# Mean squares of queries and keys: one wide square and a sum by heads, in place of three squares with running sums

## What was changed

ScalarE takes one square over the 384 columns of queries and key into `rb`, without running sums. VectorE sums `rb` by heads into `ss` as the first operation of its rope products, and signals this with a new semaphore `sq_sum`; GpSimd's mean squares wait for that in place of ScalarE's signal, and the second rope product, which overwrites `rb`, waits for it too.

```diff
--- before.py
+++ after.py
@@ -453,6 +453,7 @@
         misc_free = signal("misc_free", len(MISC))
         qkv_mm = signal("qkv_mm", 2 * U0)
         qkv_act = signal("qkv_act", 2 * U0)
+        sq_sum = signal("sq_sum", 2 * U0)
         rope_mul = signal("rope_mul", 2 * U0)
         rope_sum = signal("rope_sum", 2 * U0)
         qk_rstd = signal("qk_rstd", 2 * U0)
@@ -981,10 +982,8 @@
 
                     wait(qkv_mm, 2 * e + t + 1)
                     nc.scalar.activation(vh0[:, e % 4, t, :], bank[t][:, 3 * P:4 * P], ACT.Copy, scale=1.0 / WS)
-                    for k in range(3):
-                        last = nc.scalar.activation(rb[:, t, k, :], bank[t][:, k * P:(k + 1) * P], ACT.Square,
-                                                    accum_out=ss[:, 3 * t + k:3 * t + k + 1])
-                    last.then_inc(qkv_act.handle, 1)
+                    nc.scalar.activation(rb[:, t].rearrange("p k h -> p (k h)"), bank[t][:, 0:3 * P],
+                                         ACT.Square).then_inc(qkv_act.handle, 1)
 
                 def key_norm(e, t):
                     wait(rope_sum, 2 * e + t + 1)
@@ -1129,7 +1128,7 @@
                     for t in ts:
 
                         k3 = slice(3 * t, 3 * t + 3)
-                        wait(qkv_act, 2 * u + t + 1)
+                        wait(sq_sum, 2 * u + t + 1)
                         pool.sem_inc(passed_pool, 1)
                         link(nc.gpsimd.tensor_scalar(ms[:, k3], ss[:, k3], 1.0 / (HD * WS * WS), 1e-6,
                                                      ALU.mult, ALU.add))
@@ -1219,12 +1218,16 @@
                 def rope_products(e, t):
 
                     wait(qkv_act, 2 * e + t + 1)
+                    dve.sem_inc(passed_dve, 1)
+                    nc.vector.tensor_reduce(ss[:, 3 * t:3 * t + 3], rb[:, t], AX.X, ALU.add)\
+                        .then_inc(sq_sum.handle, 1)
                     nc.vector.scalar_tensor_tensor(out=vl0[:, e % 4, t, :], in0=bank[t][:, 3 * P:4 * P],
                                                    scalar=1.0 / WS, in1=vh0[:, e % 4, t, :],
                                                    op0=ALU.mult, op1=ALU.subtract)
                     src = bank[t][:, 0:3 * P].rearrange("p (k h) -> p k h", k=3)
                     nc.vector.tensor_tensor(ra[:, t], src, ropec[:, t], ALU.mult)
                     swapped = src.rearrange("p k (j i) -> p k j i", j=2)[:, :, ::-1, :]
+                    wait(sq_sum, 2 * e + t + 1)
                     nc.vector.tensor_tensor(rb[:, t].rearrange("p k (j i) -> p k j i", j=2), swapped,
                                             ropes[:, t].rearrange("p k (j i) -> p k j i", j=2), ALU.mult)\
                         .then_inc(rope_mul.handle, 1)
```

## The computation

```python
def rms_norm(x, scale):
    var = jnp.mean(jnp.square(x), axis=-1, keepdims=True)
    return x * jax.lax.rsqrt(var + EPS) * scale

q = jnp.einsum('btd,ndh->btnh', x, q_kernel)
kv = jnp.einsum('bsd,ckdh->cbskh', x, kv_kernel)
k, v = (kv[0], kv[1])
q = apply_rope(rms_norm(q, q_norm_scale), positions)
k = apply_rope(rms_norm(k, k_norm_scale), positions)
logits = jnp.einsum('btkgh,bskh->bkgts', qg * ATTN_SCALE, k)
probs = jax.nn.softmax(jnp.where(mask, logits, finfo.min), axis=-1)
enc = jnp.einsum('bkgts,bskh->btkgh', probs, v)
```

## The kernel as it stood

| quantity | before |
|---|---|
| median of 3 runs (lowest, highest) | 3238.66 us (3238.3, 3246.78) |
| the profiled execution: its time, its span | 3241.18 us, 3239.4 us |
| mean granted TensorE clock | 0.882 |
| busy over the span: TensorE, VectorE, ScalarE, GpSimd | 88%, 74%, 59%, 38% |
| busy from 1306 to 1356 us (steady first attention): TensorE, GpSimd, ScalarE, VectorE | 46.77, 42.65, 41.27, 39.93 us, clock 1.00 |

### One profiled run, no edit

How to read it: one execution, slowest core, us unless ns; L and a number is a source line. 1 busy time by engine, 2 the same in 40 slices (tenths; PEclk the granted TensorE clock), 3 DMA queues, 4 the chain that set the end, 5 groups by cost and what they waited for, 6 DMA issues and landing times.

```text
span 3239.4 us, 78129 instructions
## 1 busy us (share of the span) xinstructions
PE 2866.4 (88%) x24744; PEld 2144.0 (66%) x24744; DVE 2384.5 (74%) x7937; ACT 1910.6 (59%) x7033; POOL 1223.2 (38%) x1775
## 2 busy tenths in 40 slices
PE   2889988899888998989989899889998899988998
PEld 1566765668666775667756677566775667756687
DVE  7776868767687676876768767686777867677676
ACT  3763747537485474845758356573656726576274
POOL 0762028520385104841058300682017720176202
PEclk6999789996899869998699977999779996899978
DMA  6000000000000000000000000000000000000000
GB/s 260 8 5 8 5 15 1 8 8 2 15 5 5 8 2 15 5 5 8 2 15 5 8 5 2 15 5 8 5 2 15 5 8 5 5 12 5 8 5 8
DMA packets 18682, 43.28 MB, mean 13 GB/s; under 512 B 1683, under 2 KB 11027, under 8 KB 17844
## 3 DMA queue, kind: packets, MB, share of 16 engines
q1 hardware_dynamic: 18230, 37.82, 3.4%
HBM read 33.55 MB, written 4.26 MB: 12 GB/s over the span
## 4 chain that ended last, share of the span: by engine, by line
PE 43%; DVE 16%; issue 15%; ACT 13%; POOL 10%; DVEq 0%; POOLq 0%; ACTq 0%
PE bank L624 11%; PE bank L626 10%; PE bank L625 10%; ACT arena L1012 6%; PE bank L844 6%; POOL arena L1125 5%; PE bank L679 2%; POOL farena L1171 2%; ACT arena L1002 2%; POOL arena L1141 2%; ACT arena L985 1%; DVE arena L1215 1%; PE bank L638 1%; DVE arena L1240 1%; DVE xs L1205 1%
## 5 line engine op out<-in xcount | busy, mean ns | idle before, releaser
L1171 POOL TENSOR_TENSOR farena<-farena 128x256 f16<-128x256 f32 x352 | 237.3, 677 | 913.6 <-ACT farena L1069 913.6
L1012 ACT ACTIVATE arena<-arena,small 128x128 f32<-128x128 f32 (+1 forms) x1024 | 450.7, 444 | 67.7 <-DVE small L1322 67.1
L1125 POOL TENSOR_SCALAR arena<-arena,small 128x128 f32<-128x128 f32 (+1 forms) x512 | 393.8, 781 | 102.1 <-DVE small L1255 102.1
L624 PE MATMUL bank<-hth,whi 128*128 128x256 f16 x1536 | 424.6, 276 | 0.0
L625 PE MATMUL bank<-htl,whi 128*128 128x256 f16 x1536 | 423.5, 276 | 0.0
L626 PE MATMUL bank<-hth,wlo 128*128 128x256 f16 x1536 | 423.1, 275 | 0.0
L1060 ACT ACTIVATE farena<-bank 128x256 f32<-128x256 f32 x352 | 134.3, 382 | 475.7 <-PE bank L626 388.9
L1317 DVE CUSTOM_DVE_ANT_0 arena<-bank,con 128x128 f32<-128x128 f32 (+1 forms) x1024 | 308.5, 355 | 50.5 <-PE bank L626 34.1
L844 PE MATMUL bank<-con,arena 128*128 128x128 f32 x1536 | 322.0, 384 | 22.3 <-ACT arena L1012 22.2
L1018 ACT ACTIVATE arena<-bank 128x512 f16<-128x512 f32 x384 | 222.9, 589 | 200.6 <-PE bank L844 200.0
L1328 DVE TENSOR_TENSOR arena<-bank,arena 128x512 f16<-128x512 f32 x384 | 251.9, 686 | 108.3 <-ACT arena L1018 107.5
(11 more groups left out here) (184 smaller groups left out, 8760.1 us busy)
## 6 DMA issues: line engine op xcount, KB each, us to landing
arena<-in_wall_dram SPq DMA_DIRECT2D x16, 730.0 KB, 6.1
gate<-gates_dram SPq DMA_DIRECT2D x32, 256.0 KB, 3.6
xin<-in_x_dram SPq DMA_DIRECT2D x18, 256.0 KB, 3.0
out_dram<-xs SPq DMA_DIRECT2D x16, 256.0 KB, 2.2
whi<-in_wmod_dram SPq DMA_DIRECT2D x2, 1536.0 KB, 9.9
farena<-in_wall_dram SPq DMA_DIRECT2D x4, 730.0 KB, 6.0
wlo<-in_w2t_dram SPq DMA_DIRECT2D x1, 1024.0 KB, 4.8
con<-in_con_dram SPq DMA_DIRECT2D x1, 456.0 KB, 12.3
```

What stands on the lines that cost most here:

```text
L624: nc.tensor.matmul(dst, lhs[0], rhs[0], start=start, stop=False, skip_group_check=skip)
L1012: nc.scalar.activation(a, a, ACT.Exp, bias=nb1[:, y, 4 * t + j:4 * t + j + 1], accum_out=sum1[:, s, t, 4 * gr + j:4 * gr + j + 1])\
L1125: nc.gpsimd.tensor_scalar(a, a, ri0[:, y, 2 * t + k:2 * t + k + 1], None, ALU.mult).then_inc(p_norm.handle, 1)
L1171: nc.gpsimd.tensor_tensor(fl[:, z, :], fa[:, z, :], fh[:, z, :], ALU.subtract)\
```

## Expected

TensorE, busy 46.77 of 50 us, was taken nearly to bound the first attention, in a ring with GpSimd. A charge of 0.23 us over 128 steps made 29 us, about 19 kept: 3258 us, range 3222 to 3290.

## Measured

The kernel now needs 2.0% more time.

The kernel became slower: 3308.64 us (3299.39 to 3310.78) against 3238.99 us, a ratio of 1.0204 with a 95% interval of 1.0179 to 1.0229, so clearly slower, by close to 2%.

A forecast was written before the change was run, and what follows sets the result against it.

The forecast's parts named there:

- VectorE comes to its part after the squares, so ScalarE's shorter time ends no wait in the first half: First half of a step: VectorE came to its part 0.3 us after the squares, so it did not wait for ScalarE.
- The sum takes 0.46 us from start to start: Added sum over 384 columns on VectorE: taken as 0.46 us, like the nearest row, a product over 384 columns.
- The sum moves the mean squares back by 0.6 us and the rope sum by 0.46: First half, GpSimd: mean squares pushed from 1320.91 to about 1321.5, rope sum by 0.46 us, so normalised probabilities come later.
- The delay comes back only to the next squares but one, a ring of two steps, so half of it is charged: 0.23 us a step: First attention: delay returns over TensorE after two steps; half charged, 0.23 us a step, 29 us over 128 steps.
- Some of the loss hides in TensorE's order, so 29 us become 19: First attention: some of the 29 us should be hidden in TensorE's order, leaving about 19.
- In the second half, and in the ramps, less on ScalarE and more on VectorE nearly cancel: Second half of steps and ramps: -0.4 us on ScalarE and +0.46 on VectorE nearly cancel.
- The strongest way to the other side: ScalarE's program holds the ring, and its relief brings 3213 us: In-order ScalarE holds back key norms, exponentials, copies; 0.8 us less shortens the ring 0.2 us a step; faster: chance 0.20.
- VectorE would be busy some 45 of 50 us: Steady part of the first attention: with the sum, VectorE's busy time rises from 39.93 to about 45 of 50 us.

## Review

### Why the direction was right and the size was not

The change cost 66.8 us of first attention, 2.0% of the whole time, where 19 us (0.6%) were forecast. The main cause is where the sum stands in VectorE's program: in the first half of each step it lies behind the masked maxima and ahead of all that GpSimd needs from VectorE, on a ring through GpSimd, TensorE, ScalarE and VectorE that closes once in each step. That the delay would reach TensorE over GpSimd's probabilities was forecast rightly; how often it would be charged was not. With the sum in the first half alone the first attentions took 41.2 us more than before, with the sum in the second half alone 23.0 us more. The place was shown by moving the sum: a spare sum put there into the kernel before, with nothing waiting for its result, took 3288.8 us and stretched the steady steps from 8.30 to 8.82 us; put behind the reciprocals, it took 3236.6 us, the time of before, and the steady steps stayed at 8.30 us.

- *VectorE comes to its part after the squares, so ScalarE's shorter time ends no wait in the first half.* Right. With the wide square and no sum at all the steady steps stayed at 8.30 us.
- *The sum takes 0.46 us from start to start.* Nearly right: 0.48 us (1363.88 to 1364.36), and the operation behind the maxima is followed after 0.21 us rather than 0.11, so 0.58 us in VectorE's order, of which 0.53 show in a step. The Trainium skill's page "VectorE: DVE Perf Modes", in the section "The perf-mode tier table", has this reduction in the 1× mode, one element a cycle, in every memory; at the clock of 0.96 GHz that the page gives, 384 elements are an estimated 0.40 us. The trace shows more, 0.55 us for one and 0.48 from start to start.
- *The sum moves the mean squares back by 0.6 us and the rope sum by 0.46.* Too little: counted from TensorE's first group of transposes in a steady step, the mean squares began 0.92 us later than before and the rope sum 0.64 us later. The rope sum had waited for VectorE's product; now it follows the mean squares in GpSimd's order.
- *The delay comes back only to the next squares but one, a ring of two steps, so half of it is charged: 0.23 us a step.* This is the step that failed. The transposes that wait for GpSimd stand first in TensorE's step, ahead of the scores and of the transposes of queries and key whose results VectorE needs before its maxima. The ring closes in one step, and each steady step lost 0.53 us, 25.9 us over six such steps in each of eight passes. The wait of TensorE for GpSimd, 0.41 us, on which the prediction built stands ahead of another group of transposes, the second of the step; the first group had no idle time before the change, and 0.55 us after it.
- *Some of the loss hides in TensorE's order, so 29 us become 19.* Wrong. Of the 0.58 us that the sum took in VectorE's order, only 0.05 did not show in a steady step. TensorE's idle time did not absorb it: over four steady steps it grew from 1.83 us to 4.15 us.
- *In the second half, and in the ramps, less on ScalarE and more on VectorE nearly cancel.* Right in the steady steps, wrong in three steps of each pass and in its ramps. With the sum in the second half alone the steady steps took 8.28 us, but those with a layer norm or the router between the halves took 0.6 us more, 15.0 us in all, and the whole first attentions 23.0 us more. In those steps VectorE is late by that work, and mean squares that had come early from ScalarE now wait behind it: 1.00 us of GpSimd's time in one of them in the changed kernel. The first three steps of the passes, the ramp, lost 15.7 us with both sums.
- *The strongest way to the other side: ScalarE's program holds the ring, and its relief brings 3213 us.* The relief is real but small: without the sum the kernel took 3225.95 us, 0.9964 of before (0.9937 to 0.9992), and 8.6 us of first attention less, all of it outside the steady steps.
- *VectorE would be busy some 45 of 50 us.* This was the wrong thing to look at, and too high: it is busy 82% of the steady stretch, and one such sum a step at another place cost nothing. The Trainium skill's page "Perfetto Trace Analysis", in the section "Identifying the Most-Contended Engine", names the engine with the highest occupancy as the one to optimise first (for TensorE it goes by other measures). By that rule alone, work moved from ScalarE (27.57 of 33.20 us) to VectorE (25.86, the least busy of the four) would have looked harmless. The runs show that here the place in the order decided.

The mean squares' wait, 126.7 us for ScalarE before and 269.9 us for VectorE after, is not needed to explain the steady steps: the spare sum, for which they did not wait, gave the same 8.82 us. But the path over them ends only 0.13 us ahead of the one over VectorE's reciprocal, so by themselves they would have cost an estimated 0.4 us a step (0.53 less 0.13); no run delayed them alone. What the first steps of a pass lost, and the 9.0 us between the halves of step 15 with the sum in the second half alone, was not taken apart.

### What to carry to other kernels

Before moving work to a less busy engine, write down the loop that closes once per step, with each engine's order in it, and see whether the new operation stands on it; if it does, charge its whole start-to-start time to every such step (here 0.48 us, where a steady step lost 0.53). Look also at what stands ahead of it in the new engine's order: here the mean squares, which came early from ScalarE, became as late as the layer norm operation in front of the sum on VectorE. A spare operation of the same size, put at two places in the order of the old kernel, tells place from load in two runs.

### What the runs showed of the hardware

On average, one square over 384 columns with no running sum took 487 ns on ScalarE, where three over 128 columns took 283 ns each and their accumulator reads 216 ns each. The three together took 0.87 us from the first start to the last end in one step, as each read overlapped the next square. The sum over 384 columns of fp32 took 550 ns on VectorE, about as long as a product of 384 columns from PSUM (547 ns).
